# Order of the experts and spread of the second search in a two-block mixture-of-experts kernel

## The edit

Experts are taken 0 to 7 with the first pair, then 7 to 0 with the second, so that 15 experts are loaded in place of 9, into alternating slots; only expert 7 serves two units in a row. Each load's 16 pieces fall two to a step in the unit ahead of it (one to a step over two units for the ninth load). Two lists instead of three are made ahead of unit 0; every other list is made two units ahead. The second search has three rounds in each of units 0 to 4, in steps 1, 3 and 5 on VectorE, and its counts on TensorE are one step earlier than the VectorE work that reads them; ties, fill, rank and place lie in unit 5, steps 0 to 3. VectorE does a round behind the step's h_lo and scaling, and its weight pieces behind the round. The diff is cut to its core.

```diff
-    LOADS = list(range(E)) + [0]
-    SLOT = [0, 1, 0, 0, 1, 0, 1, 0, 1]
-    USES = [(0, 0), (1, 0), (2, 0), (2, 1), (1, 1)] + [(n, p) for n in range(3, E) for p in range(2)] + [(E, 1)]
+    LOADS = list(range(E)) + list(range(E - 2, -1, -1))
+    SLOT = [n % 2 for n in range(len(LOADS))]
+    USES = [(n, 0) for n in range(E)] + [(n, 1) for n in range(E - 1, len(LOADS))]
     U = len(USES)
     UNITS = [(LOADS[n], p) for n, p in USES]
     LAST_USE = [max(u for u in range(U) if USES[u][0] == n) for n in range(len(LOADS))]
         for u, j, w, k in steps:
             PIECES.setdefault((u, j), []).append((n, w, k))
 
-    EARLY_LIST = 3
+    SECOND = E
+    AHEAD = 2
     HOTS, LISTS = {}, {}
-    for v in range(EARLY_LIST, U):
-        if v == EARLY_LIST:
-            u, spans, at = 2, [(0, 8), (8, 16)], 2
-        elif v == EARLY_LIST + 1:
-            u, spans, at = 2, [None] * 3 + [(0, 6), (6, 11), (11, 16)], 7
-        else:
-            u, spans, at = v - 2, [(0, 3), (3, 6), (6, 9), (9, 12), (12, 14), (14, 16)], 7
-        for j, span in enumerate(spans):
-            if span:
-                HOTS[u, j] = (v,) + span
-        LISTS[u, at] = v
-    TURN_AT = {u: 5 for u in range(U - 1)}
-    TURN_AT[EARLY_LIST - 1] = 6
+    for v in range(AHEAD, U):
+        for j, span in enumerate([(0, 3), (3, 6), (6, 9), (9, 12), (12, 14), (14, 16)]):
+            HOTS[v - AHEAD, j] = (v,) + span
+        LISTS[v - AHEAD, J - 1] = v
+    TURN_AT = 5
 
     DOWNS = [[(1, 6)], [(1, 7)], [], [(0, 0)], [(0, 1)], [(0, 2)], [(0, 3), (0, 4)], [(0, 5)]]
 
-    ROUNDS = {(n // J, n % J): n for n in range(DIGITS)}
-    LAST_ROUND = (DIGITS // J, DIGITS % J)
+    ROUNDS = {(n // 3, 1 + 2 * (n % 3)): n for n in range(DIGITS)}
+    COUNTS = {(u, j - 1): n for (u, j), n in ROUNDS.items()}
+    DONE = DIGITS // 3
+    TIES, FILL, RANK, PLACE = ((DONE, j) for j in range(4))
...
-            for v in range(EARLY_LIST):
+            for v in range(AHEAD):
                 route_list(r, pe, v, UNITS[v])
             turn_rows(0, 0)
             turn_rows(0, 1)
             for u in range(U):
                 for j in range(J):
                     multiply_up(u, j)
-                    if (u, j) in ROUNDS:
-                        route_count(r, pe, 1, ROUNDS[u, j])
-                    if (u, j) == LAST_ROUND:
+                    if (u, j) in COUNTS:
+                        pe.wait_ge(r.index_ready, AHEAD + u)
+                        route_count(r, pe, 1, COUNTS[u, j])
+                    if (u, j) == TIES:
+                        pe.wait_ge(r.index_ready, AHEAD + u)
                         route_ties(r, pe, 1)
+                    if (u, j) == RANK:
+                        route_rank(r, pe, 1)
                     if (u, j) in LISTS:
+                        if u <= DONE:
+                            pe.wait_ge(r.tried, r.STAGES + (r.STAGES if u == DONE else 3 * (u + 1) + 1))
                         route_list(r, pe, LISTS[u, j], UNITS[LISTS[u, j]])
-                    if u + 1 < U:
-                        if j == TURN_AT[u]:
-                            turn_rows(u + 1, 0)
-                        if j == TURN_AT[u] + 1:
-                            turn_rows(u + 1, 1)
+                    if u + 1 < U and j in (TURN_AT, TURN_AT + 1):
+                        turn_rows(u + 1, j - TURN_AT)
                     for before, k in DOWNS[j]:
                         if u >= before:
                             multiply_down(u - before, k)
-                    if (u, j) == LAST_ROUND:
-                        route_rank(r, pe, 1)
...
             route_open(r, dve, chain, 1)
             for u in range(U):
                 for j in range(J):
-                    pieces = PIECES.get((u, j), [])
-                    n = ROUNDS.get((u, j))
-                    if (u, j) == LAST_ROUND:
-                        route_split(r, dve, 1)
-                    if n is not None:
-                        route_kept(r, dve, chain, 1, n)
-                    for piece_of in pieces[:1]:
-                        weight_lo(*piece_of)
-                    if n is not None:
-                        route_add(r, dve, chain)
                     hidden_lo(u, j)
                     if j == 1 and u:
                         scale(u - 1)
-                    if n is not None:
+                    if (u, j) in ROUNDS:
+                        n = ROUNDS[u, j]
+                        route_kept(r, dve, chain, 1, n)
+                        route_add(r, dve, chain)
                         route_next(r, dve, chain, 1, n)
-                    if (u, j) == LAST_ROUND:
+                        if n == DIGITS - 1:
+                            route_split(r, dve, 1)
+                    if (u, j) == FILL:
                         route_fill(r, dve, chain, 1)
-                    if (u, j) == (EARLY_LIST - 1, 0):
+                    if (u, j) == PLACE:
                         route_place(r, dve, chain, 1)
-                    for piece_of in pieces[1:]:
-                        weight_lo(*piece_of)
+                    for n, w, k in PIECES.get((u, j), []):
+                        weight_lo(n, w, k)
                     if (u, j) in HOTS:
                         v, first, last = HOTS[u, j]
                         route_hot(r, dve, UNITS[v], first, last)
                     if (u, j) in LISTS:
                         route_index(r, dve, LISTS[u, j], UNITS[LISTS[u, j]])
-                    if u + 1 < U:
-                        if j == TURN_AT[u]:
-                            rows_lo(u + 1, 0)
-                        if j == TURN_AT[u] + 1:
-                            rows_lo(u + 1, 1)
+                    if u + 1 < U and j in (TURN_AT, TURN_AT + 1):
+                        rows_lo(u + 1, j - TURN_AT)
+                        if j > TURN_AT:
                             gains(u + 1)
             scale(U - 1)
```

More of the change, by code:

```diff
@@ L454, in __init__ @@
         self.hot_ready, self.listed, self.index_ready = sem("hot_ready"), sem("listed"), sem("index_ready")
-    STAGES = DIGITS + 2
+    STAGES = DIGITS + 3
     def wide(self, v):
@@ L496, in route_kept @@
 def route_kept(r, dve, chain, p, n):
-    dve.wait_ge(r.counted, r.STAGES * p + n + 1)
+    dve.wait_ge(r.counted, (r.STAGES - 1) * p + n + 1)
     chain.did(dve.tensor_scalar(r.kept[:], r.count, float(r.s.CAP), r.c.digit_f[:, n:n + 1], ALU.is_ge, ALU.mult))
@@ L528, in route_fill @@
 def route_fill(r, dve, chain, p):
-    dve.wait_ge(r.counted, r.STAGES * p + DIGITS + 1)
+    dve.wait_ge(r.counted, (r.STAGES - 1) * p + DIGITS + 1)
     chain.did(dve.tensor_scalar(r.need[:], r.count[:, 0, :], -1.0, float(r.s.CAP), ALU.mult, ALU.add))
@@ L544, in route_place @@
     TT, R = r.s.TT, r.R
-    dve.wait_ge(r.counted, r.STAGES * p + DIGITS + 2)
+    dve.wait_ge(r.counted, (r.STAGES - 1) * p + DIGITS + 2)
     chain.did(dve.tensor_tensor(r.rank[:], r.run, r.fits[:], ALU.mult))
@@ L555, in route_place @@
     chain.settle()
+    dve.sem_inc(r.tried, 1)
 def route_count(r, pe, p, n):
@@ L757, in gather @@
             def gather(u):
-                if u in (0, EARLY_LIST):
+                if u in (0, SECOND):
                     for written, value in table_out[UNITS[u][1]]:
@@ L916, in _ @@
                         weight_hi(n, w, m)
-                    if u + 1 < U:
-                        if j == TURN_AT[u]:
-                            rows_hi(u + 1, 0)
-                        if j == TURN_AT[u] + 1:
-                            rows_hi(u + 1, 1)
+                    if u + 1 < U and j in (TURN_AT, TURN_AT + 1):
+                        rows_hi(u + 1, j - TURN_AT)
         @block.vector
```

## The computation

```python
def ffn(x, gate_w, w1, w2):            # B, T, C = 4, 1024, 256; E = 8; cap = 256
    probs = softmax(einsum('BTC,CE->BTE', x, gate_w))
    top_p, top_idx = top_k(transpose(probs, (0, 2, 1)), cap)
    xin = take_along_axis(x[:, None], top_idx[..., None], axis=2)
    h = gelu(einsum('BElC,ECH->BElH', xin, w1))
    y = einsum('BElH,EHC->BElC', h, w2) * top_p[..., None]
    return zeros.at[b_idx, top_idx].add(y)
x = x + 0.5 * ffn(layernorm(x), gate_w, w1, w2)
x = x + causal_attention(layernorm(x), W1, b1, Wp, bp)
x = x + 0.5 * ffn(layernorm(x), gate_w, w1, w2)
```

## Baseline

| what | value |
| --- | --- |
| time, median of 3 runs | 1832.57 us (1830.31 to 1838.18) |
| the profiled execution's own time | 1835.69 us |
| its span | 1833.6 us, mean granted clock 0.887 |
| TensorE busy | 1517.8 us (83%) |
| VectorE busy | 1161.1 us (63%) |
| ScalarE busy | 766.3 us (42%) |
| GpSimd busy | 480.3 us (26%) |
| first up product of block 1, last of block 2 | 107.0 us, 1815.4 us |
| six up products of a step, on the chain, steady | 1.39 us |
| twelve down products of a slice, on the chain, steady | 1.43 us |
| subtraction for the hidden low part (h_lo), mean | 689 ns |
| a round's kept, add, trial, thr, base, means | 265, 202, 204, 169, 208 ns |
| one-hot (hot), busy of 512 | 102.7 us |

### Its profile

One profiled execution on the slowest core, in us unless ns is written; L12 is line 12 of the kernel. 1 busy time (PEld: TensorE's weight loads), 2 busy tenths in 40 slices (PEclk: granted clock), 3 DMA queues, 4 the chain that ended last, 5 costly groups with the idle time before them and its releaser, 6 DMA issues. The chain is left out here.

```text
span 1833.6 us, 28906 instructions
## 1 busy us (share of the span) xinstructions
PE 1517.8 (83%) x10384; PEld 1082.7 (59%) x10384; DVE 1161.1 (63%) x3582; ACT 766.3 (42%) x1380; POOL 480.3 (26%) x453
## 2 busy tenths in 40 slices
PE   3268999999923888988999889888833899999997
PEld 2157888888823434453445444543332788888886
DVE  6766465555433877778776877786366855555552
ACT  2134454454411154543554445444611534444542
POOL 2021544444331012101211121112102134444442
PEclk9579999999966698998799889986965999999998
DMA  2813343444232233432333233423022324334432
GB/s 92 278 59 82 55 96 82 93 93 91 34 68 63 61 96 80 86 77 86 83 72 75 92 78 67 86 70 66 1 93 82 81 59 87 80 78 93 93 70 24
DMA packets 87435, 146.83 MB, mean 80 GB/s; under 512 B 10816, under 2 KB 71104, under 8 KB 84160
## 3 DMA queue, kind: packets, MB, share of 16 engines
q1 hardware_dynamic: 62720, 110.91, 22.5%
q0 software_dynamic: 24576, 34.10, 11.5%
HBM read 98.31 MB, written 50.59 MB: 81 GB/s over the span
## 5 line engine op out<-in xcount | busy, mean ns | idle before, releaser
L1557 ACT ACTIVATE expo_a<-bankB_a 128x1024 f32<-128x1024 f32 (+3 forms) x384 | 298.9, 811 | 302.2 <-PE bankB_a L1491 299.8
L912 ACT ACTIVATE act_f<-up 128x512 f32<-128x512 f32 x256 | 153.0, 598 | 425.4 <-PE up L820 425.4
L1474 PE MATMUL bankA_a<-sk_a,sq_a 63*128 63x512 f32 (+3 forms) x768 | 252.0, 463 | 63.5 <-DVE first_top_a L1622 22.1
L837 PE MATMUL down<-w_hi,h_hi 128*128 128x256 f32 x1024 | 297.8, 291 | 0.0
L837 PE MATMUL down<-w_lo,h_hi 128*128 128x256 f32 x1024 | 290.1, 283 | 0.0
L837 PE MATMUL down<-w_hi,h_lo 128*128 128x256 f32 x1024 | 290.0, 283 | 0.0
L948 DVE TENSOR_TENSOR w_lo<-w_in,w_hi 128x256 fp32r<-128x256 f32 x288 | 121.5, 422 | 258.0 <-ACT w_hi L890 257.8
L1474 PEld LDWEIGHTS bankA_a<-sk_a,sq_a 63*128 63x128 f32 x768 | 119.7, 209 | 247.6 <-DVE first_top_a L1622 103.2
L954 DVE TENSOR_TENSOR h_lo<-act_f,h_hi 128x512 fp32r<-128x512 f32 x256 | 176.3, 689 | 84.4 <-ACT h_hi L914 84.4
L1399 POOL TENSOR_SCALAR_AFFINE_SELECT expo_a<-expo_a 128x512 f32<-128x512 f32 x128 | 81.3, 637 | 547.8 <-ACT expo_a L1557 547.8
L820 PE MATMUL up<-xs_hi,w_hi 128*128 128x512 f32 x512 | 206.3, 403 | 3.3 <-DVE xs_lo L932 3.3
(11 more groups left out here) (172 smaller groups left out, 2310.7 us busy)
## 6 DMA issues: line engine op xcount, KB each, us to landing
w_in<-in_L_ffn_w_dram SPq DMA_DIRECT2D x36, 1024.0 KB, 5.4
sq_a<-q_rows SPq DMA_DIRECT2D x32, 256.0 KB, 5.4
sk_a<-k_rows SPq DMA_DIRECT2D x32, 256.0 KB, 7.2
table<-row_n SPq DMA_DIRECT2D x4, 1056.0 KB, 8.1
table<-row_a SPq DMA_DIRECT2D x4, 1056.0 KB, 5.3
xin<-in_L_attn_x_dram SPq DMA_DIRECT2D x4, 1024.0 KB, 9.5
xin_a<-x SPq DMA_DIRECT2D x4, 1024.0 KB, 7.1
q_rows<-qk_hi_a SPq DMA_DIRECT2D x16, 256.0 KB
```

The lines of the kernel that those rows point to most:

```text
L837: last = pe.matmul(down[:, q, 0:C], h[:, k, cut], w[:, slot, j, :], start=(j == 0 and m == 0), stop=(j == J - 1 and m == len(terms) - 1))
L912: act.activation(act_f[:, j % 2, :], up[:, j % 2, :], ACT.Gelu)
L1474: pe.matmul(bankA[:, k, 0:k1 - k0], sq[rows, g % NS, h % 2, qt * P:(qt + 1) * P], sk[rows, g % NS, h % 2, k0:k1], start=True, stop=True).t ...
L1557: ringB.emptied(act.activation(ex[:, i % NX, p:G:2, 0:HALF - cols(i)], bankB[:, p, :, 0:HALF - cols(i)], ACT.Exp, scale=SCALE))
```

## Forecast, written ahead of the run

The prediction took TensorE to set the time past the start of each experts block. +14 and +2 us a block made +32 over two blocks, taken as 28: 1860 us, range 1838 to 1880, chance of slower 0.80.

## On the chip

The edit cost 1.6% of the run time.

The kernel after takes 1862.24 us (median of 4 runs, 1856.45 to 1866.43) against 1831.46 us before (the three runs above and a fourth beside these); the ratio is 1.0165, 95% interval 1.0138 to 1.0192. It is slower by 30.8 us.

The account below looks back on a forecast made before the run.

Parts of the forecast that it names:

- The sum: Both experts blocks: +14 us a block over units 0 to 5, +2 in steady units; +32 us in all, 28 taken.
- all that spreading the search can save: Five intervals after unit 0 in an experts block: 13.0 us over steady ones, with a little of unit 0, per block.
- the count in step 2 waits 2.1 us: TensorE, step 2: VectorE's trial comes 4.9 us after step 1's first product, against 2.8 us of products; 2.1 us wait.
- the count in step 4 waits 1.5 us: TensorE, step 4: VectorE, with two weight pieces and three one-hots every step, runs behind; about 1.5 us wait.
- such a unit takes 30.5 us: Units 1 to 4, with the waits and three counts (1.05 us): about 30.5 us each.
- the turned rows wait 2.1 us: TensorE, behind round three of a unit: the turned rows wait about 2.1 us because VectorE runs behind.
- the second weight piece per step: Seven steady units: another 0.42 us piece ahead of the turned rows costs about 0.35 us a unit, +2 a block.
- one list less in front: Ahead of unit 0: taking away the third list saves almost nothing, since unit 0 waits for its gathered rows.
- the strongest way to the other side: Units with rounds: hidden buffers absorb VectorE's lag, 26.5 us a unit, 1826 us; faster by over 0.5% had chance 0.10.

## Afterwards

### Why the prediction was right, and where a step of it was not

The main cause: in the kernel after, each search round stands on VectorE behind the step's h_lo (the subtraction for the hidden low part; in step 1 four scalings stand before the round as well), so VectorE idles for ScalarE's two passes while work that could be done lies behind it, and the trial then reaches TensorE's count late. With the round alone moved ahead of h_lo the kernel took 1828.5 us in place of 1862.2, level with the kernel before (ratio 0.9988, 0.9958 to 1.0018); with the rounds left out, 1800.0 us against 1807.8 for the kernel before so treated. So the 15 expert loads in place of 9 are not what made it slower. That VectorE's queue is strictly first in, first out is what the Trainium skill states in "TensorE: Matmul & The Clock Gate", section "Architectural detail: the array is 16× 32×32, not 1× 128×128". The trace agrees: in step 1 of unit 1 of the second block VectorE idled 1.26 us ahead of h_lo, and the round behind it began at 1456.10, though its count was made at 1449.41.

- The sum. The forecast added 14 us a block in the first six units and 2 in the rest, 32 us in two blocks, and took 28 and 1860 us; measured 1862.24, 30.8 more than before. In the second block the first six units cost 16.2 us more (first up product to step 6 of unit 5, steps counted from 0: 158.0 us before, 174.2 after), the rest nothing. The two errors, 2 us a block too few and 2 too many, cancelled; that the total lies so close is in part luck. The 4 us were taken off because VectorE might be quicker; it was not: h_lo took 691 ns in place of 689, a weight piece 419 in place of 422.
- Forecast: all that spreading the search can save is 13.0 us a block, the excess of the five intervals behind unit 0 over steady ones. Too high: with the rounds left out, the kernel before takes 127.2 us for these five in place of 134.8. So only 7.7 us belong to the rounds, and most of the rest to ties, ranks and lists, which stay (one interval of 29.4 us there, one of 28.4 in the kernel after without rounds).
- Forecast: the count in step 2 waits 2.1 us for a trial behind ScalarE's passes, h_lo and the scalings. Right: 2.00 us in each of units 1 to 4, by the addition of single durations along one step.
- Forecast: then VectorE runs behind and the count in step 4 waits 1.5 us. This step was wrong: that wait is 0.45 us at most. Where the clock stayed up behind the first wait (unit 3), VectorE took 5.1 us from one trial to the next and TensorE 4.65 between the two counts, so it lacked only 0.45. In the three other units the products behind the 2.00 us wait ran at the lower clock and lost some 1.6 us, and the second wait was 0.25 us or none. That the clock would fall was not in the forecast at all.
- Forecast: such a unit takes 30.5 us. Measured 29.65 to 31.01, but in part by luck. The forecast's own terms, 24.36 for the steady unit, 2.1, 1.5 and 2.1 of waiting and 1.05 for three counts, add up to 31.1. What the trace shows is 24.4, 2.00, 0.45, 1.84 and some 1.0, which is the 29.65 of unit 3; the other three units had 1.6 us of low clock in place of the second wait.
- With the scalings put behind the round, VectorE's work between two trials grew from 5.1 to 6.7 us, the first count waited 0.43 us and the second 2.04, and the kernel took 1870.5 us. The sum of the two waits stayed: the limit is the whole row of VectorE's work from the first h_lo to the second trial, which began too late, and not the order inside it.
- Forecast: the turned rows wait 2.1 us behind round three. Right in kind: 1.84 us, and 1.41 in unit 4.
- Forecast: the second weight piece per step costs 0.35 us in seven steady units, +2 a block. Wrong as a sum: ten steady intervals took 241.09 us against 241.45. The term itself exists (24.40 us in units with two pieces a step, 24.06 with one), but the diff also moves the piece from ahead of h_lo to behind it, and that gives 0.30 back in a steady unit; the kernel before with that alone fell from 24.36 to 24.06 us a unit and from 1832.4 to 1821.9 us. The description of the change names that move, and the forecast left it unpriced.
- Forecast: one list less in front saves almost nothing. Right: the first up product stands at 107.0 us in both. Ahead of it TensorE waits 4.8 us for gathered rows, where it waited 1.1 us for them and 3 us more for the one-hots of the third list.
- Forecast: the strongest way to the other side: the three rounds fit at 26.5 us a unit, 1826 us. That is what the order could have given and missed by the place of one group: with the round ahead of h_lo units 1 to 4 take 26.2 to 26.8 us and the kernel 1828.5.
- Spreading the rounds over more units hurts by itself once a round is badly placed: the kernel before had eight rounds in one interval of 30.0 us, now four intervals with three rounds each take 29.65 to 31.01. Even well placed it gained nothing over the kernel before: the rounds cost 28.6 us there and 22.6 in the kernel before.

### What to carry to other kernels

Price a helper computation threaded through a pipeline by the latest time at which its result reaches the other engine, adding durations along the in-order stream, and not by the busy share of the engine that does it. Put it into the gap where its engine waits anyway: ahead of the instruction that waits, when its own input is already there. Where the forecast puts waits of 1.6 us and more on the matrix engine, allow for a fall of the clock behind them (here some 1.6 us where it came, and it did not always come), and price every move in a diff, also those that look like tidying.

### What was not expected of the hardware

- In an otherwise dense stretch a wait of 2.00 us was followed by a fall of the granted clock: six up products behind it took 2.70 us instead of 1.39. It was so in some units only: the stretches of units 1 to 4 show 0.94, 0.94, 1.00 and 0.94, each with a wait of 2.00 us at the count of step 2. In unit 5 a wait of 1.58 us, for the mask of the ties, had slow products behind it in the kernel after and with the round ahead of h_lo (0.94 in both), and none in the kernel after without rounds (1.00), whose wait was the same 1.58 us. The 2.6 us wait of the kernel before at a one-hot list was followed by slow products too (0.63 us). With waits of at most 0.9 us at the counts and the turned rows (round ahead of h_lo) the clock was 1.00 in units 1 to 4. What decides between units with equal waits was not tried.
- The attention, whose code is untouched, lasted 793.0 us in the profiled run of the kernel before (first turned rows to the last of the gate, 557.4 to 1350.4) and 783.6 in that of the kernel after (574.0 to 1357.6), at a mean granted clock of 0.86 and 0.88; in the other kernels 788.2 to 795.2. So the two profiled spans differ by only 23.1 us where the medians differ by 30.8, and the two blocks together by 32.6. What sets that clock in the attention was not tried.
